# Low-half terms moved to the end of each product, a split state product, a last tile on VectorE, and new instruction orders

## The diff under test

Each product now waits for the tokens' high half, does all terms with it, and only then waits for the low half and adds that term; `token_rows` does it one k tile late. The state product `ds` is two products of 64 output rows each, in place of one that also computed two unused quarters. The last of the four final tiles is normalised on VectorE straight from mean and root; its variance plus epsilon is computed there as well, and GpSimd does only the power. All four lists have new orders.

```diff
-            def channel_tiles(dst, columns, act_h, act_l, tok, needs=None):
+            def channel_tiles(dst, columns, act_h, act_l, tok, low_ready):
...
-                        last = three(dst[:, j * n:(j + 1) * n], hi[w][:, k, c0:c0 + P], low_of(w, slice(None), k, slice(c0, c0 + P)),
-                                     act_h[:, k, tok], act_l[:, k, tok], j == 0 and k == 0, k == KD - 1)
+                        high, low = hi[w][:, k, c0:c0 + P], low_of(w, slice(None), k, slice(c0, c0 + P))
+                        products(dst[:, j * n:(j + 1) * n], [(high, act_h[:, k, tok]), (low, act_h[:, k, tok])],
+                                 j == 0 and k == 0, False)
+                low_ready()
+                for j, (w, c0) in enumerate(columns):
+                    for k in range(KD):
+                        last = products(dst[:, j * n:(j + 1) * n], [(hi[w][:, k, c0:c0 + P], act_l[:, k, tok])], False,
+                                        k == KD - 1)
...
                 for k in range(nk):
-                    needs(k)
+                    if mixed and k == nk - 1:
+                        low_terms(k - 1)
+                    high_ready(k)
...
+                    if k and not (mixed and k == nk - 1):
+                        low_terms(k - 1)
...
-                    pe.wait_ge(xl_done, h + 1)
+                    pe.wait_ge(xh_done, h + 1)
...
-                            pe.wait_ge(ffn[n]["hl"], h * NPAIR + k + 1)
+                            pe.wait_ge(ffn[n]["hh"], h * NPAIR + k + 1)
...
-                ready(mm(dst[:], xbn[:, c, DXB:2 * DXB], xw.rearrange("p h d -> p (h d)"), start=True, stop=True),
-                      f"ds{c}")
+                for g in range(NG):
+                    last = mm(dst[g * HD:(g + 1) * HD, 0:GH * HD], xbn[:, c, DXB + g * HD:DXB + (g + 1) * HD],
+                              xw[:, g * GH:(g + 1) * GH, :].rearrange("p h d -> p (h d)"), start=True, stop=True)
+                ready(last, f"ds{c}")
...
+                if (n, a) == ("ffn1", NT - 1):
+                    dve.wait_ge(s["mv"], done)
+                    v.tensor_scalar(f["ve"][:, a:a + 1], f["mv"][:, a, 1:2], EPS, None, ALU.add).then_inc(ve_last, 1)
...
+            def last_norm(i):
+                dve.wait_ge(lns["ffn1"]["rs"], i + 1)
+                normed("ffn1", range(i, i + 1), yout, LN["ffn1"]["rs"], ylast_done)
```

The parts of the lists that the prediction speaks of (`hi` is a weight's high half, `split` the tokens', `rest` the sum that decides the branch, `hs` the normalised tile's turn, `small`, `bc` and `z` products of it):

```diff
 "pe"
-        ("up0", 0, 1), ("up0", 0, 2), ("up0", 0, 3), ("restsum", 0), ("branch", 0), ("up0", 0, 4), ("up0", 0, 5),
-        ("tr", 1), ("down0", 0), ("up0", 1, 0), ("up0", 1, 1), ("up0", 1, 2), ("up0", 1, 3), ("up0", 1, 4),
-        ("up0", 1, 5), ("hs", 0), ("down0", 1), ("join", 0), ("small", 0), ("z", 0), ("bc", 0, 0), ("bc", 0, 1),
...
+        ("up0", 0, 1), ("up0", 0, 2), ("restsum", 0), ("up0", 0, 3), ("branch", 0), ("up0", 0, 4), ("tr", 1),
+        ("up0", 0, 5), ("down0", 0), ("up0", 1, 0), ("up0", 1, 1), ("up0", 1, 2), ("up0", 1, 3), ("hs", 0),
+        ("up0", 1, 4), ("up0", 1, 5), ("small", 0), ("bc", 0, 0), ("bc", 0, 1), ("down0", 1), ("join", 0),
...
 "act"
-        ("hi", "wk"), ("split", 0), ("hi", "wv"), ("hi", "wq"), ("k", 0), ("hi", "up0a"), ("split", 1),
-        ("rest", "up0a"), ("hi", "up0b"), ("k", 1), ("xa", 0), ("hi", "dn0"), ("tr", 0), ("hi", "wssm"), ("hi", "wz"),
-        ("rest", "up0b"), ("up0", 0, 0), ("up0", 0, 1), ("rest", "dn0"), ("uph0", 0, 1), ("up0", 0, 2),
...
+        ("hi", "wk"), ("split", 0), ("hi", "wv"), ("hi", "wq"), ("k", 0), ("split", 1), ("hi", "up0a"),
+        ("rest", "up0a"), ("k", 1), ("hi", "up0b"), ("xa", 0), ("hi", "dn0"), ("tr", 0), ("hi", "wssm"),
+        ("rest", "up0b"), ("rest", "dn0"), ("up0", 0, 0), ("up0", 0, 1), ("up0", 0, 2), ("uph0", 0, 1), ("up0", 0, 3),
...
```

More of the change, by code:

```diff
@@ L104 @@
         ("k", 0), ("v", 0), ("q", 0), ("out", 0), ("k", 1), ("v", 1), ("q", 1), ("tr", 0), ("out", 1), ("up0", 0, 0),
[8 rows of a table removed]
-        ("turned", 2), ("fc2", 1), ("turned", 3), ("tq", 0), ("restsum", 1), ("wout", 1), ("branch", 1),
[8 rows of a table added]
+        ("fc2", 0), ("turned", 2), ("turned", 3), ("fc2", 1), ("restsum", 1), ("tq", 0), ("wout", 1), ("branch", 1),
         ("up1", 0, 0), ("up1", 0, 1), ("up1", 0, 2), ("up1", 0, 3), ("tq", 1), ("up1", 0, 4), ("up1", 0, 5),
@@ L118 @@
     "act": [
[11 rows of a table removed]
-        ("fc1", 7), ("rest", "up1"), ("rest", "dn1"), ("x2", 1), ("ynorm", 0), ("turned", 2), ("turned", 3),
[4 rows of a table removed]
-        ("last", 3),
[9 rows of a table added]
+        ("decays", 1), ("silu", 0), ("hi", "dn1"), ("x2", 0), ("z", 3), ("silu", 1), ("silu", 2), ("silu", 3),
[6 rows of a table added]
+        ("last", 2),
     ],
     "dve": [
-        ("lo", "wk"), ("split", 0), ("lo", "wv"), ("lo", "wq"), ("v", 0), ("cum", 0), ("vh", 0), ("lo", "up0a", 0),
-        ("lo", "up0a", 1), ("split", 1), ("res", 0), ("stats", "attn", 0), ("v", 1), ("cum", 1), ("vh", 1),
[11 rows of a table removed]
-        ("stats", "ssm", 0), ("y", 3), ("tq", 0), ("exact", 1), ("fc2", 1), ("sumy", 1), ("stats", "ssm", 1),
[4 rows of a table removed]
[3 rows of a table added]
+        ("lo", "dn0", 2), ("res", 1), ("lo", "wssm", 0), ("stats", "attn", 1), ("up0", 0, 0), ("exact", 0),
[4 rows of a table added]
+        ("stats", "ffn0", 1), ("spread", 0), ("pairs", 0), ("spread", 1), ("hsl", 1), ("state", 0), ("y", 0),
[4 rows of a table added]
+        ("fc1", 7), ("fc2", 0), ("sumy", 0), ("stats", "ssm", 0), ("tq", 0), ("exact", 1), ("fc2", 1), ("sumy", 1),
[4 rows of a table added]
     ],
@@ L158 @@
         ("res", 0), ("res", 1), ("uph0", 0, 1), ("uph0", 0, 2), ("uph0", 0, 3), ("uph0", 0, 4), ("uph0", 0, 5),
-        ("uph0", 1, 1), ("root0", 0), ("uph0", 1, 2), ("uph0", 1, 3), ("uph0", 1, 4), ("uph0", 1, 5), ("root0", 1),
-        ("twice", 0), ("twice", 1), ("xdt", 0), ("xdt", 1), ("xw", 0), ("xw", 1), ("x2", 0), ("xdt", 2), ("dx", 0),
-        ("dx", 1), ("gate", 0), ("dx", 2), ("xdt", 3), ("gate", 1), ("rms", 0), ("xw", 2), ("gate", 2), ("dx", 3),
[1 row of a table removed]
+        ("uph0", 1, 1), ("root0", 0), ("uph0", 1, 2), ("uph0", 1, 3), ("dx", 0), ("uph0", 1, 4), ("uph0", 1, 5),
+        ("root0", 1), ("dx", 1), ("xdt", 0), ("xw", 0), ("xdt", 1), ("xw", 1), ("twice", 0), ("gate", 0), ("xdt", 2),
+        ("twice", 1), ("dx", 2), ("xw", 2), ("dx", 3), ("xdt", 3), ("gate", 1), ("gate", 2), ("rms", 0), ("x2", 0),
[1 row of a table added]
         ("uph1", 0, 4), ("uph1", 0, 5), ("uph1", 1, 1), ("uph1", 1, 2), ("uph1", 1, 3), ("uph1", 1, 4),
@@ L302, in build @@
         nm_done, nmr_done = ({n: sem(f"{s}_{n}") for n in nmr} for s in ("nm_done", "nmr_done"))
+        ve_last = sem("ve_last")
         lns = {n: {s: sem(f"{s}_{n}") for s in ("part", "r", "stats", "mv", "ve", "rs")} for n in LN}
@@ L309, in build @@
          rms_step, rms_done, gl_done, glh_done, gll_done, m_done, ya_done, qh_done, ql_done, yout_done, step_done,
-         ygt_done) = (sem(n) for n in (
+         ygt_done, ylast_done) = (sem(n) for n in (
             "xh_done xl_done k_done kv_done cum_done vh_done xa_done th_done tl_done vx_done hsc_done twice_done "
@@ L314, in build @@
             "yi_done yb_done y_done st_step st_done z_done silu_done yg_done ss_done rms_step rms_done gl_done "
-            "glh_done gll_done m_done ya_done qh_done ql_done yout_done step_done ygt_done").split())
+            "glh_done gll_done m_done ya_done qh_done ql_done yout_done step_done ygt_done ylast_done").split())
         release = {}
@@ L401, in _ @@
             for i in range(NT):
-                sp.wait_ge(yout_done, i + 1)
+                sp.wait_ge(*((yout_done, i + 1) if i < NT - 1 else (ylast_done, 1)))
                 sp.dma_start(out[tile_tokens(i)], yout[:, i, :]).then_inc(stored, 16)
@@ L421, in _, with products @@
             skipped = set()
-            def three(dst, lh, ll, rh, rl, first, last):
-                pairs = [(lh, rh)] + ([(lh, rl)] if rl is not None else []) + ([(ll, rh)] if ll is not None else [])
+            def products(dst, pairs, first, last):
+                pairs = [(left, right) for left, right in pairs if left is not None and right is not None]
                 for n, (left, right) in enumerate(pairs):
@@ L438, in channel_tiles @@
                     for k in range(KD):
-                        if needs and j == 0:
-                            needs(k)
-                        last = three(dst[:, j * n:(j + 1) * n], hi[w][:, k, c0:c0 + P], low_of(w, slice(None), k, slice(c0, c0 + P)),
-                                     act_h[:, k, tok], act_l[:, k, tok], j == 0 and k == 0, k == KD - 1)
+                        high, low = hi[w][:, k, c0:c0 + P], low_of(w, slice(None), k, slice(c0, c0 + P))
+                        products(dst[:, j * n:(j + 1) * n], [(high, act_h[:, k, tok]), (low, act_h[:, k, tok])],
+                                 j == 0 and k == 0, False)
@@ L443, in channel_tiles, with token_tile @@
+                low_ready()
[3 more added lines that the diff above has]
```

(88 more changed lines are left out.)

## What the kernel has to compute

```python
x = ln(x + ((cumsum(k * v) * denom) * q) @ Wo.T)          # q, k, v = x @ W.T
x = ln(x + qlinear(silu(gate(x)) * up(x)))                # integer weights minus 128, scaled; hidden 704
hs = layernorm(x, ln_w, ln_b)
x = ln(x + mamba2(hs) + gelu(hs @ fc1 + b1) @ fc2 + b2 + x)  # the sum has x once as residual of the block, once outside
x = ln(x + down(silu(g * gate_s) * (u * up_s)) * down_s)  # ternary weights, hidden 704
# mamba2: z, xb, B, C, dt = hs @ W_in; 8 heads of 64, state 64; y = scan(decay, dt * x * B, C) + D * x
#         (y * silu(z)) normalised by its rms, then @ W_out
```

## Where the time went without the edit

| what | value |
| --- | --- |
| median of 3 runs | 143.79 us |
| profiled execution's own time | 142.82 us |
| its span, slowest core | 141.1 us (cores 139.5 to 141.1) |
| mean granted TensorE clock of the cores | 0.976 to 0.986 |
| TensorE busy | 120.2 us, 85% |
| VectorE / ScalarE / GpSimd busy | 100.9 / 92.6 / 57.5 us |
| TensorE waits for the first low half of the tokens | 1.67 us, at 7.23 us |
| TensorE at the first branch, waiting for nothing that is shown | 1.34 us, at 32.56 us |
| TensorE waits for turned tokens' low halves at up products | 0.34 us at 37.28 us, 0.18 us at 123.25 us |
| TensorE waits for the low half of hidden values | 0.98 us at 47.35 us, 0.86 us at 132.35 us |
| one fp16 matmul of 256 columns follows another by | 0.11 us |

### One profiled run, no edit

The page is one execution under the profiler, slowest core; times in us unless marked ns, Lnnn a source line. Parts: engine busy times, 40 slices in busy tenths (PEclk is TensorE's granted clock), DMA queues, the critical chain, the costliest instruction groups (busy, mean ns, idle before and its releaser), DMA issues.

```text
span 141.1 us, 2534 instructions; the slowest of 8 cores (139.5 to 141.1 us)
## 1 busy us (share of the span) xinstructions
PE 120.2 (85%) x876; PEld 93.3 (66%) x876; DVE 100.9 (72%) x217; ACT 92.6 (66%) x166; POOL 57.5 (41%) x108
## 2 busy tenths in 40 slices
PE   6595958987995599999999999999999999699610
PEld 4384836877784377847578545579899988588400
DVE  0359668939889665969969769799965037499960
ACT  3444687897769559956996989663915502967341
POOL 7200120077168338720299424100067603357681
PEclk9999996899999999999999999999999999999996
DMA  4999999991000000000297000000000000000022
GB/s 110 199 311 325 314 331 216 298 315 52 0 7 0 5 5 2 0 0 0 78 331 225 2 0 0 7 0 0 0 5 0 0 0 5 0 2 0 0 84 74
DMA packets 3983, 11.65 MB, mean 83 GB/s; under 512 B 512, under 2 KB 2048, under 8 KB 3584
## 3 DMA queue, kind: packets, MB, share of 16 engines
q1 hardware_dynamic: 3968, 11.44, 26.7%
HBM read 10.92 MB, written 0.52 MB: 81 GB/s over the span
## 4 chain that ended last, share of the span: by engine, by line
PE 62%; ACT 9%; DMA 7%; DVE 7%; POOL 4%; issue 4%; SPq 4%; POOLq 0%; DVEq 0%
PE bank L427 37%; DMA stage_a<-in_up0b 7%; PE bank L478 7%; PE bank L605 5%; PE bank L596 3%; PE bank L615 2%; PE bank L623 2%; PE bank L587 2%; DVE hsl L910 1%; ACT xn L793 1%; SPq L369 1%; ACT ffn_w L710 1%; PE bank L644 1%; POOL rs_ffn L1207 1%; ACT hat L799 1%
## 5 line engine op out<-in xcount | busy, mean ns | idle before, releaser
L1221 POOL TENSOR_TENSOR hl<-h,hh 128x256 f16<-128x256 f32 x20 | 16.3, 823 | 12.1 <-ACT hh L784 12.1
L768 ACT ACTIVATE sg<-bank,cols 128x256 f32<-128x256 f32 x20 | 9.3, 470 | 7.5 <-PE bank L427 7.4
L427 PE MATMUL bank<-th,ffn_w 128*128 128x256 f16 x60 | 12.3, 284 | 1.7 <-issue 1.3
L999 DVE SCALAR_TENSOR_TENSOR h<-bank,cols,sg 128x256 f32<-128x256 f32 (+1 forms) x24 | 11.1, 478 | 3.6 <-ACT sg L768 3.5
L1295 POOL TENSOR_TENSOR yy<-yy,zs 128x512 f32<-128x512 f32 x4 | 5.4, 1344 | 15.2 <-DVE yy L1133 15.2
L427 PE MATMUL bank<-tl,ffn_w 128*128 128x256 f16 x44 | 10.9, 279 | 0.0
L427 PE MATMUL bank<-fc_hi,ffn_w 128*128 128x256 f16 x64 | 10.8, 272 | 0.0
L427 PE MATMUL bank<-th,up_hi 128*128 128x256 f16 x44 | 9.9, 273 | 0.2 <-DVE tl L910 0.2
L427 PE MATMUL bank<-tl,up_hi 128*128 128x256 f16 x44 | 9.9, 273 | 0.0
L427 PE MATMUL bank<-early,attn_w 128*128 128x256 f16 x72 | 8.2, 273 | 1.7 <-DVE early L910 1.7
L1203 POOL TENSOR_SCALAR ve_attn<-mv_attn 128x2 f32<-128x2 f32 x2 | 0.5, 234 | 22.4 <-DVE mv_attn L958 22.4
(11 more groups left out here) (209 smaller groups left out, 372.1 us busy)
## 6 DMA issues: line engine op xcount, KB each, us to landing
stage_c<-in_dn SPq DMA_DIRECT2D x2, 768.0 KB, 10.9
stage_a<-in_up SPq DMA_DIRECT2D x1, 1408.0 KB, 7.7
stage_b<-in_fc SPq DMA_DIRECT2D x1, 1024.0 KB, 18.6
stage_a<-in_fc SPq DMA_DIRECT2D x1, 1024.0 KB, 7.7
stage_a<-in_up0b SPq DMA_DIRECT2D x1, 896.0 KB, 10.2
decay<-in_wssm SPq DMA_DIRECT2D x1, 776.0 KB, 14.1
early<-in_xt SPq DMA_DIRECT2D x2, 256.0 KB, 5.4
stage_a<-in_up0a SPq DMA_DIRECT2D x1, 512.0 KB, 7.0
```

The lines of the kernel that those rows point to most:

```text
L427: op = mm(dst, left, right, start=first and n == 0, stop=last and n == len(pairs) - 1, skip_group_check=True)
L768: nc.scalar.activation(sg[:, q % 3, :], src[:, 0:HT], ACT.Silu, scale=scale[:, 2 * p:2 * p + 1]).then_inc(f["sg"], 1)
L999: v.scalar_tensor_tensor(out=h32[p0:P, q % 3, :], in0=src[p0:P, c0:c0 + HT], scalar=scale[p0:P, t:t + 1], in1=sg[p0:P, q % 3, :], op0=ALU. ...
L1221: g.tensor_tensor(hl[:, p, tokens(h)], h32[:, q % 3, :], hh[:, p, tokens(h)], ALU.subtract).then_inc(f["hl"], 1)
```

## Measured

The kernel now needs 3.8% more time.

The changed kernel takes 149.4 us (median of 4 runs, 148.64 to 150.61) against 143.98 us before (4 runs, 143.59 to 144.89); the ratio is 1.0375, 95% interval 1.0286 to 1.0463. The profiled execution took 148.64 us. The forecast was 139.2 us, with 136.4 to 142.0 as its range.

What follows compares the result with a forecast made beforehand. The kernel was taken as bound by TensorE in its middle and chains between engines at its edges; terms sum to 6.8 us, a third lost, so 4.6 us less: 139.2 us, range 136.4 to 142.0.

Steps and rivals of the forecast that it cites:

- New orders can only fill the edges: Whole kernel: reordering helps only where TensorE idles, 2.24 of 6 us and 3.33 of 11; the middle needs less TensorE work.
- The strongest way to the other side: Packed middle: late gate products and weights stall about 3 us, edges give 1, time 145.8 us; slower by over 1%: 0.03.
- K's copy ahead of a conversion: First half's edge: copying k before converting up0b starts the chain to the second output product about 1.2 us earlier.
- high halves first: First product, second turn, last turn, last down products: starting with the high half shortens waits by some 1.3 us.
- The earlier rest sum: First branch: an earlier rest sum takes some 0.7 us off the 1.34 us that TensorE loses there.
- The turn and two up products moved into the gap at 38 to 49 us: Second half: normalised tile's turn and last two up products fill 1.8 us of TensorE's 3.33 us idle there.
- The state product in halves: Middle: if column halves overlap as the pairs products' rows do, three state products of 0.95 us give back about 1.0 us.
- The last tile: Tail: GpSimd serves four roots in turn; the last loses its own mean, variance and shift steps and gaps, 0.8 us.

## Looking back

### Why the prediction was wrong

The main cause of the slowdown is a stall of TensorE on its own instructions, at the join where its program jumps over the body of the first branch that did not run. That body had grown by 36 matmuls, and the new orders let a large load of weights run across the jump. TensorE waits 5.2 us there (mean of 8 cores) where it had waited 0.62 us or a little more for data, and the granted clock from 58 to 70 us falls from 1.00 to 0.80 (mean of the cores), by estimate another 12 x 0.20 = 2.4 us. That makes 7.6 us; with the first branch dropped from the changed kernel it took 141.4 us in place of 149.4 us, 8.0 us less. With 36 matmuls of dead code in the skipped body, and nothing else changed, the kernel before rose from 144.33 to 148.38 us.

The wait has two parts. The jump alone, with no other traffic, costs 2.1 to 3.3 us: 2.96 us with dead code, 2.1 to 2.5 us in the changed kernel with its weights' load held back. A 16 KB packet of instructions starts within 0.8 us of the last matmul ahead of the jump, takes about 1 us, and the first matmul behind the jump comes 1.6 us after its end. The rest comes from that load, 2.2 MB that the new orders issue 5.5 us ahead of the join: with it the wait is 4.3 to 5.8 us, since the packet starts only 1.7 to 3.2 us after the last matmul; it takes as long as before, and again the first matmul comes 1.6 us after its end. The Trainium skill's page "Runtime: NRT & Kernel Launch", section "Instruction fetch mechanics", says that a taken branch whose target lies outside the pages on hand forces a DMA fetch before execution goes on; the trace agrees: with the longer body the first matmul behind the jump comes only after a packet has landed, and with the shorter one it comes 0.2 to 1.1 us before the packet's end.

Step by step:

- "New orders can only fill the edges": this step failed. I priced every move of a step by what it waits for and fills, and took the branch and the join to be free places in a list. Putting `small` and two `bc` ahead of the join, with the load of weights now running across it, is what cost 8 us. The kernel still took 149.47 us with those products put back behind the join, and 148.6 us with only the load held back; no run has both undone and the branch kept. I had even counted 1.34 us of waiting behind the first branch, and did not ask what the jump at its other end depends on.
- The strongest way to the other side was put down to gate products and weights coming late, so that the packed middle stalls. That did not happen: with the branch dropped TensorE is busy 9.00 of 9 us and 12.00 of 12 us between 49 and 70 us (11.88 on one core). The place and the cause of the loss were both missed.
- K's copy ahead of a conversion, 1.2 us expected, and high halves first, 1.3 us expected: TensorE's waits up to 26 us fell from 5.35 to 4.44 us (all waits of 0.15 us or more, mean of 8 cores), and those behind 118 us from 2.48 to 2.13 us. The second output product did start earlier, but the first up product behind it then waited up to 1.3 us.
- The earlier rest sum, 0.7 us expected: the 1.34 us behind the first branch went, but TensorE now waits for the rest sum's own input, 0.5 to 1.6 us on seven cores (0.3 to 0.7 us on four before), and 0.8 us for the second turn. From 26 to 36 us all waits together went from 1.67 to 1.80 us; nothing was won.
- The turn and two up products moved into the gap at 38 to 49 us, 1.8 us expected: the normalised tile now comes late for its earlier place, a wait of 2.51 us where there was 1.72 us. With the 5.2 us at the join taken out of the changed kernel's, the waits of 36 to 62 us fell from 3.54 us (0.7 us of it for data at the old join) to 3.17 us.
- In all, I claimed 5.0 us of shorter waits and got 1.5 us (13.0 to 11.5 us, the stall at the join left out). The step that failed is the same each time: a filled gap was taken as won, without asking which engine ends the next wait.
- The state product in halves, 1.0 us expected from one of 0.95 us: that one was the longest, three fell from about 0.87 to 0.58 us each, 0.9 us. Right.
- The last tile, 0.8 us expected: from the end of the last low half on GpSimd to the end of the last normalisation it took 6.55 us before and 5.58 us after. Right, slightly low.

So without the join's price the change is worth 1.5 + 0.9 + 1.0 = 3.4 us by these rows, where 4.6 us was forecast. The run without the branch gave 2.7 us (1.9% of 144 us). The rest is found at its end: SyncE's issue of the last store takes 0.36 us in the changed kernel, and with the branch dropped 0.88 to 1.94 us on seven of the eight cores, mean of all 1.06 us. The line of the slowest core:

```profile
135.94 1.94 SPq L404 DMA_DIRECT2D out<-hat  x1
```

On these seven cores the issue began while a packet of instructions was under way and ended 0.2 to 0.4 us after it. That the store waited for this packet is not shown: in the kernel before, stores issued during such a packet took their usual 0.34 us.

What stays open is exactly how long a skipped body may be. 160 matmuls were free and 196 were not, but where the edges of the 16 KB blocks lie was not varied, so it may be the place of the jump's end and not the length that counts. Nor is a short jump enough: with the join put back ahead of the moved products the kernel still took 149.47 us, and it then waited 2.1 to 4.3 us at the next block of instructions, 21 matmuls behind the join, with the same load beside that packet. This wait is smaller than the one at the join, so it accounts for a part of the unchanged time only: the cores' mean span fell by 1.3 us, and the issue of the last store took 0.85 us more than in the changed kernel.

### What to carry to other kernels

Treat everything between a branch and its join as having a size: what is skipped is jumped over, and code added to the body that never runs cost 3 us here and a fallen clock after it. When an order is changed, look at what transfers it releases earlier; keep large loads away from the jump and from the first instructions behind it, or drop the branch where the data allows it. And a gap that gets filled is only won if the row of the next wait shows it.

### What was not expected of the hardware

- A jump over 196 or more matmuls stalled TensorE for 2.1 to 3.3 us with no load beside it and for 4.3 to 5.8 us beside one; over 160 it didn't at the jump.
- In each such stall TensorE went on 1.5 to 1.8 us after its packet of instructions had landed. A load of weights left the packet's own time at about 1 us and delayed its start from at most 0.8 us to 1.7 to 3.2 us.
- Straight code ran past the same load (188 GB/s in that stretch) without any wait. The waits came behind a jump, at once or up to 21 matmuls later.
- A stall of 3 us was followed by matmuls at twice their spacing (0.22 us against 0.11 us) on seven of eight cores: the granted clock of the 12 us from 51 us on was 0.74 to 0.86 there, and 1.00 on the eighth. After stalls of 2.1 to 2.5 us the clock fell on five of eight.
